# Language-model tower (token encoding, linear attention, slot experts): three changes of waits and order in one kernel

## The diff under test

Attention's TensorE no longer waits at its start; it waits for the two buffers that VectorE clears (`CLEARED`) only ahead of the first product that reads them, and ScalarE does so ahead of its first copy into one of them. GpSimd waits for these two before it begins its copies. The half pieces of denominators and outputs are computed and divided first; the projection waits for both pieces and then goes half, whole, whole, half instead of whole, half, whole, half. GpSimd takes the power of the variance (`rs_`) ahead of the next pair's residuals (`hb_`). In combine the 16 loads signal in eight groups instead of four, of 1, 2, 2, 3, 3, 2, 2 and 1 pairs instead of 2, 3, 5 and 6; four of the eight semaphores are those that the experts' stage used for its stores.

```diff
--- before.py
+++ after.py
@@ -122,6 +122,7 @@
             with ExitStack() as c1:
                 attend(nc, c1, lambda n: sem("at_" + n), lambda n, s, dt=F32: sb("a_" + n, s, dt, c1), bank, locals())
         late = sem("late")
+        o2_stored = [sem(f"o2_stored{i}") for i in range(4)]
         with ExitStack() as c2:
             experts(nc, c2, lambda n: sem("ex_" + n), lambda n, s, dt=F32: sb("x_" + n, s, dt, c2), bank, locals())
         with ExitStack() as c3:
@@ -493,7 +494,7 @@
     xaT = sb("xaT", [P, 3 * S])
     XB = 4 * H * M + R * 512
     xb = [g["spare"][:, XB + 2 * R * D * i:XB + 2 * R * D * (i + 1)].rearrange("p (b r d) -> p b r d", b=2, r=R) for i in two]
-    PIECES = (slice(0, 2 * S), slice(2 * S, 3 * S))
+    PIECES = (slice(2 * S, 3 * S), slice(0, 2 * S))
     bs = sb("bs", [P, 2, R, 6])
     mv = sb("mv", [P, 2, R, 2])
     ve = sb("ve", [P, 2 * R])
@@ -541,7 +542,7 @@
     sl_cp, sl_y = [sem(f"sl_copied{b}") for b in two], sem("sl_y")
     s_cT, s_yn = [sem(f"combT_stored{i}") for i in two], g["yn_stored"]
     block = ctx.enter_context(nc.Block())
-    INIT = 4
+    CLEARED, INIT = 2, 4
 
     def kv_heads(copy, h):
 
@@ -641,6 +642,8 @@
             ins.then_inc(k_mm, 1)
 
         def KV(n):
+            if n == 0:
+                pe.wait_ge(s_init, CLEARED)
             pe.wait_ge(v_ev, n + 1)
             pe.wait_ge(k_exp, NC_ * n + NC_)
             for b in two:
@@ -664,14 +667,14 @@
         def heads_out(m, which, outs, done):
 
             for b in two:
-                for i, (g_, c) in enumerate(HEAD_PAIRS[0]):
-                    ins = mm(outs[0][32 * i:32 * i + 32, b * S:(b + 1) * S], kvo[:, b, c, g_, which, :],
+                for i, (g_, c) in enumerate(HEAD_PAIRS[1]):
+                    at = 64 * b + 32 * i
+                    ins = mm(outs[1][at:at + 32, 0:S], kvo[:, b, c, g_, which, :],
                              qp[m % 2][:, c, g_, :, b, :], start=True, stop=True)
             ins.then_inc(done, 1)
             for b in two:
-                for i, (g_, c) in enumerate(HEAD_PAIRS[1]):
-                    at = 64 * b + 32 * i
-                    ins = mm(outs[1][at:at + 32, 0:S], kvo[:, b, c, g_, which, :],
+                for i, (g_, c) in enumerate(HEAD_PAIRS[0]):
+                    ins = mm(outs[0][32 * i:32 * i + 32, b * S:(b + 1) * S], kvo[:, b, c, g_, which, :],
                              qp[m % 2][:, c, g_, :, b, :], start=True, stop=True)
             ins.then_inc(done, 1)
 
@@ -688,18 +691,23 @@
             def into(b, r):
                 return bank[6 + b][:, r * D:(r + 1) * D]
 
-            for r in two:
-                for b in two:
-                    if r == 0:
-                        pe.wait_ge(o_ev, 2 * m + b + 1)
-                    mm(into(b, r), xaT[:, b * S + r * P:b * S + (r + 1) * P], wp[0][:, :], start=True, stop=False)
+            def halves(r, start):
                 for b in two:
                     rows = slice(64 * b, 64 * b + 64)
-                    ins = mm(into(b, r), xaT[rows, 2 * S + r * P:2 * S + (r + 1) * P], wp[1][rows, :], start=False, stop=True)
-                    if r:
+                    ins = mm(into(b, r), xaT[rows, 2 * S + r * P:2 * S + (r + 1) * P], wp[1][rows, :], start=start, stop=not start)
+                    if not start:
                         ins.then_inc(pj_mm, 1)
 
-        pe.wait_ge(s_init, INIT)
+            def whole(r, start):
+                for b in two:
+                    mm(into(b, r), xaT[:, b * S + r * P:b * S + (r + 1) * P], wp[0][:, :], start=start, stop=not start)
+
+            pe.wait_ge(o_ev, 2 * m + 2)
+            halves(0, True)
+            whole(0, False)
+            whole(1, True)
+            halves(1, False)
+
         QK(0, 0)
         for n in range(NI + 1):
             m, A, B = n - 1, n < NI, n > 0
@@ -815,7 +823,7 @@
         v = nc.vector
         v.memset(va[:, :, :, :, :], 1.0).then_inc(s_init, 1)
         v.memset(kvo[:, :, :, :, :, :], 0.0).then_inc(s_init, 1)
-        dve.wait_ge(s_init, INIT)
+        dve.wait_ge(s_init, CLEARED)
 
         def kvo_(m):
             dve.wait_ge(kt_mm, m + 1)
@@ -863,7 +871,7 @@
             dve.wait_ge(o_mm, i + 1)
             if m:
                 dve.wait_ge(pj_mm, 2 * m)
-            v.tensor_tensor(xaT[:, cols], bank[6 + b][:, 0:cols.stop - cols.start], rden[:, cols], ALU.mult).then_inc(o_ev, 1)
+            v.tensor_tensor(xaT[:, cols], bank[7 - b][:, 0:cols.stop - cols.start], rden[:, cols], ALU.mult).then_inc(o_ev, 1)
 
         def y_(m, b):
             i = 2 * m + b
@@ -986,6 +994,8 @@
               pair[2][:, :].rearrange("p (g t n) -> p g t n", g=2, t=4), ACT.Exp).then_inc(k_exp, 1)
 
         def va_(n):
+            if n == 0:
+                act.wait_ge(s_init, CLEARED)
             act.wait_ge(v_mm, n + 1)
             if n:
                 act.wait_ge(kv_mm, n)
@@ -1091,6 +1101,7 @@
     @block.gpsimd
     def _(pool):
         p = nc.gpsimd
+        pool.wait_ge(s_init, CLEARED)
         for w in two:
             for r in two:
                 for b in two:
@@ -1147,10 +1158,10 @@
             if l >= 0:
                 f2_(l)
                 xn_(l)
+            if 0 <= m < NI:
+                rs_(m)
             if n < NI:
                 hb_(n)
-            if 0 <= m < NI:
-                rs_(m)
 
         def sr_(i, b):
             pool.wait_ge(sl_sq, 2 * i + b + 1)
@@ -1298,7 +1309,7 @@
     s2_mm, s2_hi, s2_lo = (sem(n) for n in ("s2_mm", "s2_hi", "s2_lo"))
     u_mm, u_gl, u_act, o_mm, o_ev = (sem(n) for n in ("u_mm", "u_gelu", "u_act", "oo_mm", "oo_ev"))
     s_os = [sem(f"shuffled{i}") for i in two]
-    s_o2 = [sem(f"o2_stored{i}") for i in range(4)]
+    s_o2 = g["o2_stored"]
     x_mm, x_rz, x_ev = (sem(n) for n in ("x_mm", "x_rz", "x_ev"))
     block = ctx.enter_context(nc.Block())
     h2c, cTc = late_views(g["arena"])
@@ -2039,20 +2050,21 @@
     two = range(2)
     NP = NB // 2
     XW = D + 1
-    LOADS = (0, 2, 5, 10, NP)
+    LOADS = (0, 1, 3, 5, 8, 11, 13, 15, NP)
+    STORED = 16 * 2 * NE
     o2 = sb("o2b", [P, NP, 2 * GQ, XW])
     rz = sb("rzb", [P, 4, 2, R])
     h2, cT = late_views(g["arena"])
     h2 = h2.rearrange("p b (r d) -> p b r d", r=R)
     s_st = sem("stored")
-    s_ld = [sem(f"loaded{i}") for i in range(len(LOADS) - 1)]
+    loaded = [(sem(f"loaded{i}"), 0) for i in range(4)] + [(s, STORED) for s in g["o2_stored"]]
     c_mm, c_rz, c_ev = sem("tokens_mm"), sem("ones_and_rz"), sem("tokens_out")
     block = ctx.enter_context(nc.Block())
     pair = g["pair"]
 
     @block.sync
     def _(sp):
-        for i, done in enumerate(s_ld):
+        for i, (done, _) in enumerate(loaded):
             for n in range(LOADS[i], LOADS[i + 1]):
                 sp.dma_start(o2[:, n, :, 0:D], g["o2_d"].rearrange("t e s b q d -> t (e s) (b q) d")[n]).then_inc(done, 16)
 
@@ -2063,7 +2075,8 @@
         for n in range(NP):
             if n in LOADS:
                 i = LOADS.index(n)
-                pe.wait_ge(s_ld[i], 16 * (LOADS[i + 1] - LOADS[i]))
+                done, at = loaded[i]
+                pe.wait_ge(done, at + 16 * (LOADS[i + 1] - LOADS[i]))
             if n >= 4:
                 pe.wait_ge(c_ev, n - 3)
             for b in two:
```

## The computation

```python
h = tok(x, scale)                                    # (32, 256, 192)
# attention, on layernorm(h)
q_p, k_p = phi(q), phi(k)                            # 12 heads, 64 random features
kv = einsum('bhnm,bhnd->bhmd', k_p, v)
out = einsum('bhnm,bhmd->bhnd', q_p, kv)
out = out / (einsum('bhnm,bhm->bhn', q_p, k_p.sum(2))[..., None] + 1e-6)
y = x + out.reshape(b, n, c) @ W_proj + b_proj
h = h + (y - mean(y)) * rsqrt(var(y) + eps) * gamma + beta
# experts, on layernorm(h)
...
o = einsum('bGkemh,kehd->bGkemd', v * gelu(gate), w2) + b2
out2 = einsum('bGkpd,bGksp->bGksd', o, comb2)        # leaves by way of o2_d
out = einsum('bGPd,bGgP->bGgd', out2, comb1)         # combine
return h + out
```

## Baseline

| | us |
|---|---|
| time, median of 3 runs | 1467.19 (1465.31 to 1469.8) |
| the profiled execution's own time | 1469.58 |
| its span in the profile | 1467.8 |
| PE busy | 1301.6 (89%) |
| DVE busy | 917.8 (63%) |
| ACT busy | 732.1 (50%) |
| POOL busy | 495.5 (34%) |
| chain that ended last | SPq L2057 2%, DMA c_o2b<-o_d 1% |

### One profiled run, no edit

How to read it: one execution, slowest core, us unless ns; L and a number is a source line. 1 busy time by engine, 2 the same in 40 slices (tenths; PEclk the granted TensorE clock), 3 DMA queues, 4 the chain that set the end, 5 groups by cost and what they waited for, 6 DMA issues and landing times. The chain is left out here.

```text
span 1467.8 us, 27574 instructions
## 1 busy us (share of the span) xinstructions
PE 1301.6 (89%) x9688; PEld 1068.9 (73%) x9688; DVE 917.8 (63%) x1863; ACT 732.1 (50%) x1536; POOL 495.5 (34%) x431
## 2 busy tenths in 40 slices
PE   4379999999789977899999999999999999998735
PEld 2256666666467766788888898888888898987623
DVE  6727888888778866547556556565475565562224
ACT  4366666666347754644545545546445355452100
POOL 2622555444442232332332422423333334222100
PEclk9999999999899999999999999999999999999877
DMA  2000000000025560432634526326226335247697
GB/s 45 0 1 24 21 15 22 23 23 23 22 78 165 155 183 34 123 86 77 187 87 112 167 70 167 115 71 197 83 71 194 86 101 170 75 138 217 188 301 250
DMA packets 169002, 152.92 MB, mean 104 GB/s; under 512 B 26960, under 2 KB 163440, under 8 KB 168912
## 3 DMA queue, kind: packets, MB, share of 16 engines
q1 hardware_dynamic: 164560, 145.45, 34.5%
q10 hardware_dynamic: 4352, 6.29, 1.2%
HBM read 95.07 MB, written 41.94 MB: 93 GB/s over the span
## 5 line engine op out<-in xcount | busy, mean ns | idle before, releaser
L1982 POOL TENSOR_TENSOR x_w1l<-x_w1r,x_w1h 128x1024 fp32r<-128x1024 f32 x64 | 152.6, 2384 | 247.9 <-ACT x_w1h L1857 247.9
L1928 ACT ACTIVATE x_gl<-pair,x_b1T 128x512 f32<-128x512 f32 x128 | 88.0, 687 | 237.4 <-PE pair L1601 237.3
L1781 DVE SCALAR_TENSOR_TENSOR x_av<-pair,x_b1T,x_gl 128x512 f32<-128x512 f32 x128 | 95.9, 749 | 154.7 <-ACT x_gl L1928 154.0
L1617 PE MATMUL pair<-x_w2r,x_av 128*128 128x192 f32 x1024 | 178.3, 327 | 6.9 <-DVE x_av L1781 6.3
L1617 PEld LDWEIGHTS pair<-x_w2r,x_av 128*128 128x128 f32 x1024 | 167.3, 191 | 9.7 <-DVE x_av L1781 8.0
L1597 PE MATMUL pair<-x_sAh,x_w1h 128*128 128x512 f32 x256 | 111.5, 435 | 10.0 <-POOL x_w1l L1982 7.3
L1598 PE MATMUL pair<-x_sAl,x_w1h 128*128 128x512 f32 x256 | 101.4, 396 | 0.0
L1600 PE MATMUL pair<-x_sB,x_w1h 128*128 128x512 f32 x256 | 101.3, 396 | 0.0
L1599 PE MATMUL pair<-x_sAh,x_w1l 128*128 128x512 f32 x256 | 101.2, 395 | 0.0
L1601 PE MATMUL pair<-x_sB,x_w1l 128*128 128x512 f32 x256 | 101.1, 395 | 0.0
L861 DVE RECIPROCAL a_rden<-a_den 128x512 f32<-128x512 f32 (+1 forms) x32 | 81.4, 2544 | 4.0 <-ACT a_den L1014 4.0
(11 more groups left out here) (244 smaller groups left out, 3194.5 us busy)
## 6 DMA issues: line engine op xcount, KB each, us to landing
x_w1r<-in_L_ffn_w SPq DMA_DIRECT2D x64, 256.0 KB, 3.1
x_w1r<-in_L_ffn_w SPq DMA_DIRECT2D x128, 128.0 KB, 3.0
yn_d<-a_qp SPq DMA_DIRECT2D x16, 768.0 KB, 3.3
x_w2r<-in_L_ffn_w SPq DMA_DIRECT2D x32, 384.0 KB, 3.4
x_oS<-x_os SPq DMA_DIRECT2D x128, 96.0 KB, 2.2
c_o2b<-o_d SPq DMA_DIRECT2D x16, 768.0 KB, 10.2
arena<-yn_d SPq DMA_DIRECT2D x14, 768.0 KB, 7.7
h_d<-a_h SPq DMA_DIRECT2D x16, 384.0 KB, 2.5
```

Source lines behind the costliest of these rows:

```text
L1617: ins = mm(out, av[:, (NHC * e + h) % (NHC + 2), cols], w2r[e % 2][:, h, :], start=h == 0, stop=h == NHC - 1)
L1781: v.scalar_tensor_tensor(av[:, n % (NHC + 2), :], bank[n % 2][:, :], b1T[:, c:c + 1], gl[n % 2][:, :], ALU.add, ALU.mult).then_inc(u_act, 1)
L1928: f_(gl[n % 2][:, :], bank[2 + n % 2][:, :], ACT.Gelu_apprx_tanh, bias=b1T[:, c:c + 1]).then_inc(u_gl, 1)
L1982: p.tensor_tensor(w1l[j % 2][:, :, :, :].rearrange("p a c n -> p (a c n)"), w1r[j % 2][:, :, :, :].rearrange("p a c n -> p (a c n)"), w1h[ ...
```

## Expected

The prediction took the chain that sets the end to run through attention's start, its projection loop paced by TensorE, and DMA-bound combine: 4.6 + 7 + 5 = 16.6 us, so 1467.2 - 16.6 = 1450.6 us, range 1443 to 1458.

## On the chip

| | before | after |
|---|---|---|
| time, median | 1468.49 us (4 runs, 1465.31 to 1469.81) | 1447.14 us (4 runs, 1445.85 to 1450.97) |
| span of the profiled execution | 1467.8 us | 1444.6 us |
| VectorE busy | 917.8 us | 932.9 us |

A forecast was written before the change was run, and what follows sets the result against it.

The forecast's parts named there:

- The start: Start of attention: first products wait only for GpSimd's last fill and now start at about 74.2 us; gain 4.6 us.
- The loop: Attention's projection, 16 times: new order and GpSimd's power ahead of hb save 0.3 to 0.6 us an iteration; 7 us.
- TensorE paces this loop: Attention's projection loop: TensorE sets the pace, closely followed by VectorE; 0.45 us an iteration likeliest to be saved.
- a wait of 0.21 us: Late iterations of attention: wait for the scale, behind h2, which had waited 1.91 us for GpSimd's power.
- The end: Combine: with groups of one to three pairs most stores run under the loads, which land later; gain 5 us.
- three sizes: Combine's end: 17 us after the last loads, their 2.4 MB movable in 6.7 us, about 5 us of work remaining.
- The other side: Projection, held for both pieces, waits 0.6 us more over 16 iterations, stores only slow loads: 1472 us; chance of slower 0.03.
- The other half of that side: Combine: the stores only slow the loads; part of the case for 1472 us.

## Afterwards

### Why the prediction was right, and which of its steps was not

The prediction gave 1450.6 us with a range of 1443 to 1458, as a sum of three gains: 4.6 us at the start of attention, 7 in its loop, 5 at the end. Measured were 1447.14 us, 21.4 us less than before (ratio 0.9858, 0.9839 to 0.9877). The main cause is attention's loop, whose period fell from 18.99 us in its first and 19.17 us in its later iterations to 18.59 us in all: 8.0 us in 15 iterations by the trace. Next come the signals of the combine stage with 5.9 us (66.60 to 60.65) and the start with 4.9 us.

**The start.** It was said that the first products waited only for GpSimd's fills, which no one reads soon. Right: with the waits at the start changed alone, the products came at 73.79 us instead of 78.83, the loop behind them took 287.12 us as against 286.92, and the kernel took 1462.91 instead of 1467.24 us. These two times hold some spread of the encode stage ahead. Counted from that stage's last products it is 8.26 to 8.29 us to the first ones of attention in the six traces with the old start, and 3.39 and 3.40 us in the two with the new one: 4.9 us, against 4.6 forecast.

**The loop: the sum held, its reason only in part.** It was said that TensorE paces the loop, closely followed by VectorE, and that the new order of the projection saves 0.45 us an iteration. The size was near: 8.0 us in the loop for the 7 forecast. The step that failed is "TensorE paces this loop". It did so in the first iterations alone. The granted clock does not explain the longer period that followed: it was 1.00 in the early and the late windows of the loop before. Later a cycle set the period that does not run through the projection: GpSimd normalises, makes the next pair's residuals (`hb`), takes the power of the variance; VectorE makes h2 (attention's output with the residual added), divides the outputs of both pieces, the long and the short one, by their denominators (the scale), takes the statistics; and GpSimd waits for those. With the new order of pieces and projection alone the kernel took 1467.3 us, as against 1467.54 before, and the period was 18.59 us twice and 19.18 to 19.20 us from then on. With GpSimd's power ahead of the residuals alone the kernel took 1463.12 us, and the period was 18.99 us early and late, 2.3 us less in the loop. With both the kernel took 1458.72 us instead of 1467.24, the period was 18.59 us, and the loop took 8.0 us less: more than three times the sum of 0.3 and 2.3. The prediction took the swap for the cure of a wait of 0.21 us; it is what lets the new order count at all. That wait, of TensorE for the scaled piece, and the 1.91 us that h2 waited for GpSimd, stood in the profile before: together they were the sign of this cycle.

What the new order itself gives is 0.40 us an iteration (18.99 to 18.59), in two equal parts that the timelines show. From the weights of the last feature products to those of the projection it is 0.90 us instead of 1.10, where the projection now starts in the row shape of the products ahead of it and the idle 0.33 us ahead of its weights are gone; and the projection takes 2.55 us instead of 2.75, with one change between half and whole products fewer. Ahead of each such change the weight loads stand idle for 0.22 to 0.23 us in the iterations of both traces. The Trainium skill, TensorEngine Tiling (Array Packing), Key Properties, says that changing the tiling mode drains TensorE; the idle time at each change, absent between groups of one shape, agrees.

**The end.** It was said that transfers were saturated until the last loads landed, that six pairs were then left to compute and store, and that finer groups put this work under the loads: 5 us. The mechanism was right, and 5.9 us were measured in the stage; that the size came so near is in part luck. With the last six pairs alone split into groups of three, two and one the stage took 59.8 us and the kernel 1461.84 instead of 1467.54 us; with the first pairs alone split it took 66.4 us and the kernel 1467.52 us. So it is the size of the last groups that pays, and a first store that goes out 2.4 us sooner does not. With six pairs waiting for one signal, 15.6 us were left after the last load had landed, 51.0 us into the stage.

The forecast of 5 us came from three sizes: 17 us left before, loads that end 6.7 us later, and 5 us left behind them. In the kernel after, the last load landed 53.5 us into the stage, 2.5 us later, and 7.2 us were left. The errors, in part of opposite sign, nearly cancel: 17 - 6.7 - 5 = 5.3 us forecast, 15.6 - 2.5 - 7.2 = 5.9 us measured. More than one pair was left: the last group but one, of two pairs, started when its own load had landed, and the last pair followed it with no wait. The products of these three pairs began 11.2 us before the end, after TensorE had been idle for 4.7 us, and for the first 4.5 us the granted clock was 0.50. The eight groups of the whole change did no better than the six of the split at the end alone (60.7 and 59.8 us, one profile each).

**What is left over.** The three gains by the traces, 8.0, 5.9 and 4.9, and 0.5 us in the last iteration behind the loop make 19.3 us; the medians fell by 21.4, with an interval of 18 to 24 us, and the two profiled spans by 23.2. Of the 3.9 us between, 3.0 lie in the last expert, which is not changed: 86.27 us before and 83.30 after. In the traces of the six kernels that have a part of the change, none of which touches this stretch, it took 81.73 to 86.02 us. So it is within the spread from one execution to another, nothing shows it as a gain of the change, and the profile before lay at the long end. The rest is 0.5 us in encode and 0.4 in the other experts. The granted clock of this stretch differs between the two profiles, 0.83 in one window before where 1.00 was granted after; that it is the cause of the whole spread was not tested.

**The other side** was that waiting for both pieces costs the projection 0.6 us an iteration. It does not: in the trace after, the projection's weights follow with no idle row in early and late iterations. TensorE waits there only at the two last projections, with less work ahead of them: 0.60 us (before 0.79), and 4.34 us in the last one, where before it had waited 2.06 and 1.52 us for the two pieces. Even so this last iteration got 0.5 us shorter. But there is no margin: the weights start 0.05 us after the scale of the long piece ended (347.36 and 347.41 us), and that is also the delay with the new order alone, where TensorE waits for this scale 0.32 us. This suggests that the path through denominators, reciprocals and scales is by now as long as TensorE's own work; no run tests it. The other half of that side, that the stores slow the loads, came to the 2.5 us above.

### What to carry to other kernels

When a loop's period grows after its first iterations, as here from 18.99 to 19.17 us, look for a cycle of other engines that returns to its own start, and add up its rows: a saving on the engine that looks busiest is worth next to nothing (here 0.3 us) until that cycle is shorter, and the two changes must be tried together (8.0 us). In a queue of one engine put what another engine waits for ahead of what is needed an iteration later. At the end of a stage that is bound by transfers, make the last signals small (6.8 us of the stage here); finer first ones gave 0.2 us.

### What the runs showed of the hardware

h2, attention's output with the residual added, is an operation of VectorE with two inputs in SBUF and a scalar. It takes 414 ns (median of 64, 409 to 421) where GpSimd is idle, and 704 ns (405 to 766) in the kernel after, where it runs beside GpSimd's additions, which themselves take 0.67 instead of 0.55 us. The four operations of an iteration take 2.44 to 2.58 us against 1.41 in 14 of the 16 iterations; in the first they take 1.75 us, and in the last, where GpSimd has no such additions left, 1.40. This accounts for VectorE's 15 us more of busy time.

```profile
L834 DVE SCALAR_TENSOR_TENSOR a_h<-a_yg,a_rs,a_hb x64: 409/414/421, 121.3 to 409.9; 128x192 f32<-128x192 f32 x64
```

```profile
L842 DVE SCALAR_TENSOR_TENSOR a_h<-a_yg,a_rs,a_hb x64: 405/704/766, 115.6 to 396.1; 128x192 f32<-128x192 f32 x64
```

The first is the view of the h2 tile of the kernel before, the second that of the kernel after: least, median and greatest duration in ns. It cost no time here, as h2 still ended by the time that the first denominator was ready: h2 ended at 341.13 us, and the reciprocal began at 341.16 us, 0.51 us after ScalarE had begun with the denominators (340.65). With the order of pieces and projection changed alone there is an early iteration in which VectorE visibly waits for ScalarE, 1.07 us, and there too the reciprocal begins 0.51 us after ScalarE (122.16 and 122.67 us). But the slower h2 has used up the slack that the swap had won. The Trainium skill, SBUF — State Buffer, Who interferes with whom, says that an instruction of VectorE with two SBUF inputs contends with one of GpSimd that reads SBUF; the slower rows on both engines agree.

The wait for the last loads also costs clock. With the combine stage's signals split at the end alone, the 64 products of two pairs took 2.82 us at a granted clock of 1.00 (2.4 GHz), then TensorE waited 2.98 us for the last load, and the 32 products of the last pair took 2.80 us, at 0.50 (1.2 GHz). By these two rows the lower clock costs about 1.4 us of the tail, an estimate; no run kept the clock up there.
